# Expert layers of a decoder: results added into one row per token by accumulating scatters

### Which function is being tuned?

```
# third sublayer, then x = layernorm(x + L0_ffn(x))
probs = softmax(xn @ Wr + br); scores, idx = top_k(probs, 2)
full = relu(xn @ W1_e + b1_e) @ W2_e + b2_e            # for each expert e
c = einsum('ef,efh->eh', relu(b1), W2) + b2; c_total = c.sum(axis=0)
output = sum(scores[..., None] * (sel_full - c_sel + c_total), axis=2)
return residual + output
...
# sixth sublayer, then x = layernorm(x + L1_ffn(x))
probs = softmax(xt @ Wg); topv, topi = top_k(probs, 2); topv = topv / sum(topv)
h = gelu(einsum('td,edf->tef', xt, Wu)); y = einsum('tef,efd->ted', h, Wd)
moe = einsum('ted,te->td', y, cw)                      # cw: topv at topi
shared = gelu(xt @ W1) @ W2
return shared + moe
```

### Which lines change?

`results` has one row for each token. SyncE first fills these rows with `x` (in `m1` after the shared expert's result was added), and the scatters add to them (`compute_op=ALU.add`). As the two choices of a token may be in two tiles, a scatter waits until the tile before it has landed; the two halves of one tile belong to one expert and never share a token. At the end one row per token is read: in `m1` straight into `x`, in `m0` into a buffer that VectorE adds to `x`, so that ScalarE's doubling of `x` in `m0` goes. Unused slots keep rows of their own.

```diff
@@ -841,11 +842,10 @@
         shift = sb("shift", [128, TT])
         yrow = sb("yrow", [128, 2, 2, D])
         if shared:
-            fin = sb("fin", [128, TT, 2, D])
+            fin_of = lambda g: x[:, g * GROUP:(g + 1) * GROUP, :]
+        else:
+            fin = w1[:].rearrange("p b k f -> p (b k f)").rearrange("p (t d) -> p t d", d=D)
             fin_of = lambda g: fin[:, g * GROUP:(g + 1) * GROUP]
-        else:
-            fin_in = [w1[:].rearrange("p b k f -> p (b k f)").rearrange("p (t n d) -> p t n d", n=2, d=D), w2[:].rearrange("p b f d -> p (b f) d").rearrange("p (t n) d -> p t n d", n=2)]
-            fin_of = lambda g: fin_in[g // 2][:, g % 2 * GROUP:(g % 2 + 1) * GROUP]
 
         CT_RING = 3
         if b_down is not None:
@@ -888,7 +888,7 @@
         s_soft = sem("s_soft"); s_exp = sem("s_exp"); s_hot = sem("s_hot"); s_cnt = sem("s_cnt")
         s_te = sem("s_te"); s_stored = [sem(f"s_stored{g}") for g in range(GROUPS)]; s_dve = sem("s_dve")
         s_ctw = [sem(f"s_ctw{b}") for b in range(4)]; s_ctb = sem("s_ctb"); s_ctm = sem("s_ctm")
-        s_ctp = sem("s_ctp"); s_var = sem("s_var"); s_rstd = sem("s_rstd"); s_double = sem("s_double")
+        s_ctp = sem("s_ctp"); s_var = sem("s_var"); s_rstd = sem("s_rstd"); s_kept = [sem(f"s_kept{g}") for g in range(GROUPS)]
         xrow_loaded = [sem(f"xrow_loaded{b}") for b in range(2)]
         w_loaded = [sem(f"w_loaded{b}") for b in range(2)]
         xT_raw = sem("xT_raw"); xT_split = sem("xT_split"); xT_high = sem("xT_high"); y_shared = sem("y_shared")
@@ -936,6 +936,14 @@
                     sp.dma_start(w1[:, 0, :, :], w_up[E]).then_inc(w_loaded[0], 16)
                     sp.dma_start(w2[:, 0, :, :], w_down[E]).then_inc(w_loaded[0], 16)
                 by_token = table[1:T + 1, :].rearrange("(p t) d -> p t d", t=TT)
+                result_rows = results[0:T, :].rearrange("(p t) d -> p t d", t=TT)
+
+                def keep_rows(g):
+                    t = slice(g * GROUP, (g + 1) * GROUP)
+                    if shared:
+                        sp.wait_ge(y_shared, 2 * g + 2)
+                    sp.dma_start(result_rows[:, t, :], x[:, t, :]).then_inc(s_kept[g], 16)
+
                 for g in range(GROUPS):
                     t = slice(g * GROUP, (g + 1) * GROUP)
                     if ln_rows is not None:
@@ -944,6 +952,8 @@
                 if b_down is not None:
                     for e in range(CT_RING, CT_RING + 2):
                         load_constant(e)
+                    for g in range(GROUPS):
+                        keep_rows(g)
                 sp.wait_ge(s_te, 1)
                 load_weights(TILES_SHARED)
                 if b_down is not None:
@@ -952,12 +962,17 @@
                     sp.wait_ge(s_ctm, E)
                 for j in range(TILES_SHARED + 1, TILES):
                     load_weights(j)
+                    if shared and j == TILES_SHARED + 1:
+                        for g in range(GROUPS - 1):
+                            keep_rows(g)
+                    if shared and j == TILES_SHARED + 2:
+                        keep_rows(GROUPS - 1)
 
                 for b in range(2):
                     sp.wait_ge(landed[b], 32 * len([j for j in range(TILES_SHARED, TILES) if j % 2 == b]))
                 for g in range(GROUPS):
                     t = slice(g * GROUP, (g + 1) * GROUP)
-                    sp.dma_start(fin_of(g), results[0:2 * T, :].rearrange("(p t n) d -> p t n d", t=TT, n=2)[:, t]).then_inc(s_fin[g], 16)
+                    sp.dma_start(fin_of(g), result_rows[:, t, :]).then_inc(s_fin[g], 16)
                 if x_out is not None:
                     for g in range(GROUPS):
                         sp.wait_ge(s_norm, g + 1)
@@ -976,7 +991,7 @@
                 nc.gpsimd.iota(number[:, 1, :], [[-1, TT]], base=-1, channel_multiplier=-TT, allow_small_or_imprecise_dtypes=True).then_inc(s_gconst, 1)
                 nc.gpsimd.iota(iota_lo[:], [[1, 128]], base=0, channel_multiplier=0, allow_small_or_imprecise_dtypes=True).then_inc(s_gconst, 1)
                 nc.gpsimd.iota(iota_hi[:], [[1, HALVES]], base=0, channel_multiplier=0, allow_small_or_imprecise_dtypes=True).then_inc(s_gconst, 1)
-                nc.gpsimd.iota(dump[:], [[128, HALVES]], base=2 * T + 2, channel_multiplier=1, allow_small_or_imprecise_dtypes=True).then_inc(s_gconst, 1)
+                nc.gpsimd.iota(dump[:], [[128, HALVES]], base=T + 1, channel_multiplier=1, allow_small_or_imprecise_dtypes=True).then_inc(s_gconst, 1)
                 pool.wait_ge(s_gconst, 10)
                 nc.gpsimd.affine_select(out=ident[:], in_=ident[:], compare_op=ALU.not_equal, fill=1.0, base=0,
                                         pattern=[[-1, 128]], channel_multiplier=1).then_inc(s_gconst, 1)
@@ -1016,21 +1031,24 @@
                                                      bass.IndirectOffsetOnAxis(ap=row_from[:, 2 * q + s:2 * q + s + 1], axis=0)).then_inc(xrow_loaded[b], 16)
 
                 def destinations():
-                    link(nc.gpsimd.tensor_scalar(row_f[:], ids[:], 0.0, -1.0, ALU.min, ALU.max))
                     link(nc.gpsimd.tensor_scalar(pad[:], rows_f[:], 1.0, None, ALU.min))
                     link(nc.gpsimd.tensor_tensor(pad[:], pad[:], dump[:], ALU.mult))
                     link(nc.gpsimd.tensor_tensor(pad[:], dump[:], pad[:], ALU.subtract))
-                    link(nc.gpsimd.tensor_tensor(pad[:], pad[:], row_f[:], ALU.subtract))
-                    link(nc.gpsimd.tensor_scalar(row_f[:], rows_f[:], 2.0, -2.0, ALU.mult, ALU.add))
+                    link(nc.gpsimd.tensor_scalar(row_f[:], rows_f[:], -1.0, None, ALU.add))
                     link(nc.gpsimd.tensor_tensor(row_f[:], row_f[:], pad[:], ALU.add))
                     link(nc.gpsimd.tensor_copy(row_to[:], row_f[:]))
 
                 def scatter_rows(j):
                     q, b = j - TILES_SHARED, j % 2
                     pool.wait_ge(y_copied, q + 3)
+                    if q == 0:
+                        for g in range(GROUPS):
+                            pool.wait_ge(s_kept[g], 16)
+                    else:
+                        pool.wait_ge(landed[1 - b], 32 * ((q + 1) // 2))
                     for s in range(2):
                         nc.gpsimd.indirect_dma_start(results, bass.IndirectOffsetOnAxis(ap=row_to[:, 2 * q + s:2 * q + s + 1], axis=0),
-                                                     yrow[:, b, s, :], None).then_inc(landed[b], 16)
+                                                     yrow[:, b, s, :], None, compute_op=ALU.add).then_inc(landed[b], 16)
 
                 for g in range(GROUPS):
                     pool.wait_ge(s_stored[g], 16)
@@ -1083,11 +1101,6 @@
                             high_part(weights_of(0), None, c)
                 act_e.wait_ge(s_soft, 1)
                 nc.scalar.activation(prob[:], prob[:], ACT.Exp).then_inc(s_exp, 1)
-                if b_down is not None:
-                    for g in range(GROUPS):
-                        rows_of = x[:, g * GROUP:(g + 1) * GROUP, :]
-                        nc.scalar.activation(rows_of, rows_of, ACT.Copy, scale=2.0).then_inc(s_double, 1)
-
                 def hidden(j, ft):
                     number, half, wb = weights_of(j)
                     act_e.wait_ge(h_raw, j * FT + ft + 1)
@@ -1349,7 +1362,7 @@
                 def add_constant(t):
                     if t == 0:
                         dve.wait_ge(s_ctm, E + 1)
-                    dve.wait_ge(s_double, t // GROUP + 1)
+                    dve.wait_ge(s_kept[t // GROUP], 16)
                     nc.vector.scalar_tensor_tensor(x[:, t, :], ps_ct, wsum[:, t:t + 1], x[:, t, :], ALU.mult, ALU.add).then_inc(s_sum, 1)
 
                 def split_x(j):
@@ -1451,8 +1464,8 @@
                 for g in range(GROUPS):
                     t = slice(g * GROUP, (g + 1) * GROUP)
                     dve.wait_ge(s_fin[g], 16)
-                    for n in range(2):
-                        link(nc.vector.tensor_tensor(x[:, t, :], x[:, t, :], fin_of(g)[:, :, n, :], ALU.add))
+                    if not shared:
+                        link(nc.vector.tensor_tensor(x[:, t, :], x[:, t, :], fin_of(g), ALU.add))
                     norm_stats(g)
                     if g >= 1:
                         final_shift(g - 1)
@@ -2209,7 +2222,7 @@
     E = a["wr0"].shape[1]
     rows = (TOP_K * T + E * (SLOTS - 1)) // SLOTS * SLOTS
     tables = [nc.dram_tensor(f"table{n}", (T + 1, D), fp32).ap() for n in range(2)]
-    results = [nc.dram_tensor(f"results{n}", (2 * T + rows, D), fp32).ap() for n in range(2)]
+    results = [nc.dram_tensor(f"results{n}", (T + rows, D), fp32).ap() for n in range(2)]
     flat = lambda t: t.rearrange("a s d -> (a s) d")
     sems = []
```

### Where does the old version spend its time?

How to read it: one execution, slowest core, us unless ns; L and a number is a source line. 1 busy time by engine, 2 the same in 40 slices (tenths; PEclk the granted TensorE clock), 3 DMA queues, 4 the chain that set the end, 5 groups by cost and what they waited for, 6 DMA issues and landing times. The chain is left out here.

```text
span 1648.5 us, 29045 instructions
## 1 busy us (share of the span) xinstructions
PE 1430.7 (87%) x9778; PEld 1177.0 (71%) x9778; DVE 1216.5 (74%) x2550; ACT 1020.1 (62%) x2476; POOL 903.8 (55%) x898
## 2 busy tenths in 40 slices
PE   4778999999999999599999999168899877999991
PEld 3656777777777776489999999135555536999991
DVE  5677766666666666575999999479898961868874
ACT  4666565565565565225778877357777852558883
POOL 3664554444444444106999997038677761068861
PEclk8899999999999999689999999579999985999995
DMA  4000000000000000355565663254443412137674
GB/s 154 26 27 8 27 8 8 2 8 8 1 8 8 2 1 1 110 211 183 200 243 202 235 214 135 113 180 149 128 147 112 141 51 77 52 100 256 248 217 165
DMA packets 53828, 171.60 MB, mean 104 GB/s; under 512 B 13546, under 2 KB 22708, under 8 KB 45236
## 3 DMA queue, kind: packets, MB, share of 16 engines
q1 hardware_dynamic: 44852, 145.63, 25.0%
q0 software_dynamic: 8832, 24.13, 4.7%
HBM read 151.12 MB, written 18.61 MB: 103 GB/s over the span
## 5 line engine op out<-in xcount | busy, mean ns | idle before, releaser
L307 POOL TENSOR_TENSOR a_pexp<-a_pexp,a_rsum 128x384 f32<-128x384 f32 (+1 forms) x320 | 246.4, 788 | 302.5 <-DVE a_rsum L524 302.5
L397 ACT ACTIVATE a_pexp<-a_ps,a_nmax 128x384 f32<-128x384 f32 (+1 forms) x320 | 181.2, 566 | 171.6 <-DVE a_nmax L520 171.0
L1549 PE MATMUL m_ps<-m_xT,m_w1s 128*128 128x256 f32 x1848 | 278.8, 288 | 2.3 <-issue 1.2
L1567 PE MATMUL m_ps<-m_w2s,m_hs 128*128 128x256 f32 x1848 | 272.1, 283 | 3.9 <-DVE m_hs L1387 2.7
L1549 PEld LDWEIGHTS m_ps<-m_xT,m_w1s 128*128 128x128 f32 x1848 | 244.7, 192 | 5.6 <-issue 1.8
L1567 PEld LDWEIGHTS m_ps<-m_w2s,m_hs 128*128 128x128 f32 x1848 | 240.6, 190 | 6.4 <-issue 3.9
L520 DVE TENSOR_REDUCE a_nmax<-a_ps 128x1 f32<-128x384 f32 (+1 forms) x320 | 154.1, 523 | 71.1 <-PE a_ps L621 70.1
L1789 POOL TENSOR_TENSOR s_hc<-s_h,s_bc_rows 128x1024 f32<-128x1024 f32 x64 | 151.0, 2361 | 78.1 <-DVE s_h L2031 75.9
L1015 POOL DMA_INDIRECT m_xrow<-table,m_row_from x92 | 98.0, 1065 | 154.9 <-DVE m_row_from L1301 129.1
L2031 DVE TENSOR_TENSOR_SCAN s_h<-s_dps,s_inp 128x512 f32<-128x512 f32 x128 | 149.0, 1206 | 0.0
L637 PE MATMUL a_ps<-a_ident,a_pexp 128*128 128x128 f32 x896 | 144.3, 273 | 3.4 <-ACT a_pT L256 3.0
(11 more groups left out here) (336 smaller groups left out, 3385.6 us busy)
## 6 DMA issues: line engine op xcount, KB each, us to landing
s_bc_rows<-s_bc_table SPq DMA_DIRECT2D x64, 512.0 KB, 3.7
m_w<-in_down SPq DMA_DIRECT2D x29, 1024.0 KB, 6.3
m_w<-in_up SPq DMA_DIRECT2D x23, 1024.0 KB
m_w<-in_up SPq DMA_DIRECT2D x24, 512.0 KB
m_w<-in_down SPq DMA_DIRECT2D x24, 512.0 KB
m_w<-results SPq DMA_DIRECT2D x4, 1024.0 KB, 7.9
m_fin<-results SPq DMA_DIRECT2D x4, 1024.0 KB, 7.8
tokens<-in_x SPq DMA_DIRECT2D x8, 256.0 KB, 6.2
```

The lines of the kernel that those rows point to most:

```text
L307: nc.gpsimd.tensor_tensor(pexp[:, r, 0:n], pexp[:, r, 0:n], rsum[:, r:r + 1].to_broadcast([128, n]), ALU.mult).then_inc(normed, 1)
L397: nc.scalar.activation(pexp[:, r, 0:n], ps_s[score_bank(u)][:, 0:n], ACT.Exp, bias=nmax[:, r:r + 1], accum_out=sums[:, r:r + 1]).then_inc( ...
L1549: last = nc.tensor.matmul(ps_hid[ft % RING], w1s[wb][wp][:, k, ft * 128:(ft + 1) * 128], xT[:, j % 2, xp, k, :], start=(k == 0 and wp == 0 ...
L1567: last = nc.tensor.matmul(ps_y[j % 2][:, s, :], hs[hp][:, ft % RING, s * 128:(s + 1) * 128], w2s[wb][wp][:, ft, :], start=(ft == 0 and s = ...
```

### How fast was the old version?

| | before |
|---|---|
| time, median of 3 runs | 1650.42 us |
| profiled execution: its own time / span | 1650.29 us / 1648.5 us |
| PE, DVE, ACT, POOL busy, share of span | 87%, 74%, 62%, 55% |
| HBM read / written | 151.12 MB / 18.61 MB |
| scatters (L1032) | 92 issues, 100.3 us of POOL |
| gathers (L1015) | 92 issues, 98.0 us of POOL |
| additions behind the tiles (L1455) | 2 per group of 4 token tiles, 8 per layer |
| POOL busy, 1460 to 1617 us (routed tiles of `m1`) | 115.33 of 157 us |
| PE busy, the same stretch | 150.16 of 157 us |

### Did it help?

Change in run time: +4.9%.

The kernel takes 1731.46 us (median of 8 runs, 1729.61 to 1734.87); the kernel before, timed with it, takes 1651.07 us. The ratio is 1.0486, 95% interval 1.0474 to 1.0497: 4.9% slower.

The account below looks back on a forecast made before the run. The prediction took VectorE to bound the stage behind the routed tiles and GpSimd to set the second layer's tile pace. Its terms, -17.5 + 6 + 1 + 20 = +9.5 us, gave 1659 us, range 1634 to 1684 us.

Parts of the forecast that it names:

- The gain at the two ends: Stage behind each expert layer's routed tiles: fewer VectorE additions and half the bytes read back remove about 17.5 us.
- later landing: End of each expert layer: adding scatters read their destination and land later, 3 us more a layer, 6 us in all.
- The failed step: Scatters in both streams: the sum -17.5 + 6 + 1 + 20 had no term for a longer GpSimd issue.
- The first layer's stream: Routed tiles of the first expert layer: some 9 us lie between scatter pairs, so waiting for landing costs nothing.
- The second layer's stream: Second layer's routed tiles: GpSimd sets the pace and waits 1 us a tile for landing, 20 us over some 20 tiles.
- The fill: Ahead of the first layer's expert weights: the 2 MB of kept rows go first, with 1 us allowed.
- The other side of the bet: Second layer's stream: if scatters land within 4 us, only the end terms remain, about 1640 us; faster had chance 0.39.

### Why the prediction had the direction right and the size wrong

The change was forecast to be slower, 1659 us in a range up to 1684 us; it took 1731.46 us, 80 us over the kernel before instead of 9. The main cause is the adding in the scatters. With the whole change but plain scatters, the kernel took 1645.73 us, a ratio of 0.9956 to the kernel before; with adding scatters alone, each to a row of its own and none waiting, it took 1710.41 us, 57 us over before. The remaining loss comes from adding and order together, in the second layer: waits for landing that cost 5.0 us behind plain scatters cost some 40 us behind adding ones.

**The gain at the two ends: right.** It was put at 17.5 us, less 6 us for later landing. The ends from the read of the rows on became 5.7 us and 9.9 us shorter, 15.6 us. The last scatter landed 3.77 us after its issue, not 2.41 us: 1.4 us, less than the 3 us estimated for a layer.

**The failed step: an issue was priced as unchanged.** The sum had no term for GpSimd issuing an adding scatter. It took 1.58 us (median) where a plain one took 1.0 us, twice for each tile; the means are 1619 and 1090 ns. For the same bytes it sent 144 packets where a plain one sent 48. The Trainium skill, "Collectives: The Full Stack", section "The bandwidth ceiling: the fold count and why AG ≠ RS ≠ AR", says of the step of a collective that adds that it passes two source addresses and makes a read descriptor for each. An adding scatter here sends three times the packets and not twice, so the count does not confirm that it does the same. In "DMA: Bandwidth & Descriptors", "SWDGE vs HWDGE vs iDMA", it says that GpSimd's own cores compute the descriptors of its DMAs, which fits the longer issue; no run here shows the descriptors themselves.

**The first layer's stream: forecast at no cost, measured at 38.8 us.** The stream runs from the layer's first scatter to the reading of its rows. It was right that scatters hardly wait for each other there: only the last pair did, for 2.9 us. But in the kernel before GpSimd was busy 206.00 of 230.00 us between 800 and 1030 us, VectorE 224.33 and TensorE 228.76, so there was little room for the longer issue. With the adding scatters alone the stream took 296.4 us, for 257.9 us before and 296.7 us with the change. In the kernel before, with a memset of 0.55 us on GpSimd behind each plain scatter and nothing else, the stream grew by 24.3 us, so GpSimd's time is the larger part.

A second effect shows in the timeline. Both engines subtract to make the low parts of the weights (L882). In the steady part of the kernel before VectorE's instructions of this kind took 0.68, 1.72 and 2.39 us in a tile, again and again. Two of its lines, VectorE and GpSimd:

```profile
915.04 1.72 DVE L882 TENSOR_TENSOR m_w1s<-m_w,m_w1s 128x512 fp32r<-128x512 f32 x1
...
914.89 3.02 POOL L882 TENSOR_TENSOR m_w2s<-m_w,m_w2s 128x512 fp32r<-128x512 f32 x2
```

VectorE ends at 916.76 us, 1.15 us before GpSimd's pair does (917.91 us): it was held over the first of the two subtractions and let in before the second was done. This is the kernel after; VectorE, GpSimd and TensorE:

```profile
909.51 4.16 DVE L882 TENSOR_TENSOR m_w2s<-m_w,m_w2s 128x512 fp32r<-128x512 f32 x1
916.01 4.15 DVE L882 TENSOR_TENSOR m_w1s<-m_w,m_w1s 128x512 fp32r<-128x512 f32 x1
922.89 2.56 DVE L882 TENSOR_TENSOR m_w1s<-m_w,m_w1s 128x512 fp32r<-128x512 f32 x1
...
909.32 1.30 POOL L882 TENSOR_TENSOR m_w2s<-m_w,m_w2s 128x512 fp32r<-128x512 f32 x1
910.58 2.53 POOL L882 TENSOR_TENSOR m_w1s<-m_w,m_w1s 128x512 fp32r<-128x512 f32 x2
913.28 1.89 POOL L1050 DMA_INDIRECT results<-m_yrow,m_row_to  x1 [0.17 <-issue]
915.47 1.56 POOL L1050 DMA_INDIRECT results<-m_yrow,m_row_to  x1 [0.30 <-issue]
916.52 3.08 POOL L882 TENSOR_TENSOR m_w2s<-m_w,m_w2s 128x512 fp32r<-128x512 f32 x2
...
914.64 0.97 PE L1580 MATMUL m_ps<-m_w2s,m_hs 128*128 128x256 f32 x6 [0.41 <-DVE m_hs L1400]
921.82 0.95 PE L1580 MATMUL m_ps<-m_w2s,m_hs 128*128 128x256 f32 x6 [2.63 <-DVE m_hs L1400]
```

VectorE begins at 909.51 us, just behind GpSimd's run of three, and ends at 913.67 us, 0.56 us after that run (910.58 + 2.53 = 913.11); the next one, begun at 916.01 us while GpSimd issued a scatter, ends at 920.16 us, 0.56 us after GpSimd's pair (919.60 us). VectorE makes TensorE's operands between these subtractions, so TensorE then stands 2.63 us for `m_hs`. Over the kernel such waits for VectorE's `m_hs` went from 2.7 us to 33.6 us. The Trainium skill, "SBUF — State Buffer", section "SBUF: two separate sides", says that a VectorE instruction with two SBUF inputs and a GpSimd one that reads SBUF share a port pair as an exclusive lock; these holds agree, though here one lasted over several GpSimd instructions. Over the first layer's stream VectorE's subtractions took 102.0 us before, 105.5 us with the memset and 121.2 us with the change. So the memset lacks some 16 us of the holds, where its stream lacks some 14 us of the change's. That fits, but it does not prove the holds to be the cause. With the scatters of the change moved one subtraction earlier or two later in the first layer, and nothing added, its rows came back 18 and 22 us later than in the change. So place matters, but not through these holds alone: VectorE's subtractions took 145.0 us in the first of the two kernels and only 109.7 us in the second. How the 14 us divide between holds and other effects of the adding is not settled.

**The second layer's stream: forecast at 20 us, measured at 51.8 us.** The mechanism was named rightly: GpSimd, on the chain of waits, has to wait for landing. It was mis-sized twice. The longer issue is missing again: with adding scatters alone the part from one layer's read to the other's grew by 18.9 us. And the wait was taken as 1 us a tile. GpSimd's waits from 1510 to 1712 us in the kernel after:

```profile
POOL results L1050 <- DMA results<-m_yrow,m_row_to: 39.9, 12, 5.9
```

39.9 us over the 23 tiles are 1.7 us a tile, taken in 12 waits of up to 5.9 us. The estimate set a landing of about 5.7 us behind the end of the issue against a gap of 4.1 us between two pairs of scatters. But that gap holds for every second tile only, where GpSimd has a subtraction between the pairs. Between the others the chain of the kernel before has 3.6 us, from 1485.40 + 0.97 = 1486.37 to 1490.01 us:

```profile
1484.10 0.99 POOL results L1032
...
1485.40 0.97 POOL results L1032
...
1490.01 0.99 POOL results L1032
```

In the kernel after, at such a place, a scatter landed 7.96 us after its issue began, 6.4 us after it ended (the next such one 7.45 us from its start). It is not order by itself: with plain scatters and the same waits GpSimd waited 5.0 us for landing. The granted clock fell with it: 0.90 on average over 1503 to 1710 us, for 0.99 before over the same work (1460 to 1617 us), and TensorE was busy 165.1 us for 150.2. As the chain runs over GpSimd and the landings, how much of that is on the path is not shown.

**The fill: underpriced.** 1 us was allowed for writing 2 MB of rows ahead of the first layer's weights. The first scatter came 6.6 us later, and with plain scatters in the whole change 7.3 us later. With the adding alone it was 2.5 us later, and with the memset alone 2.4 us, though neither puts a fill there; so 4 to 5 us are left for the fill and its order.

**The other side of the bet.** The prediction held that scatters that land in time would make the kernel about 1640 us. The whole change with plain scatters took 1645.73 us, so what it lacked was what accumulation does to GpSimd's issue and to landing.

### What carries over to other kernels?

Before a scatter is made to add, price its issue on the engine that issues it as well as its landing: with engines busy about 90% of the stream and more, 0.55 us more of GpSimd behind each of 92 scatters cost 38 us (1690.74 us for 1653.03), and the adding itself 57 us, for the 16 us that the shorter ends saved. A wait on the transfer before is free only while it lands within the smallest gap between two issues, so compare the landing in the busy stream with that gap, not the one in the idle tail. When an engine's program grows by even half a microsecond, look at which instructions of its neighbour now meet it.

### What did the runs show of the hardware?

- An indirect scatter of 128 rows of 1 KB that adds took 1.58 us of GpSimd (median) for 1.0 us plain, and sent 144 packets for 48. A gather of the same size stayed at 1.1 us in the mean (1065 ns before, 1099 ns after).
- It landed 3.77 us after its issue with the queues quiet, for 2.41 us plain; in the busy stream 5.4 to 9.3 us.
- A VectorE subtraction of two SBUF tiles (0.68 us) that met a run of GpSimd's subtractions took up to 5.97 us and ended in many cases about 0.56 us after the whole run. It was sometimes let in between two of them: in the kernel before one of 1.72 us ended 1.15 us before GpSimd's pair did.
